# A six-layer local-attention block: the layer normalisation ahead of the MLP, from batches of four groups to a skewed pipeline of single groups, with work moved from ScalarE to POOL and VectorE

**Profiler page.** One profiled execution on the slowest core, in us unless ns is written; L12 is line 12 of the kernel. 1 busy time (PEld: TensorE's weight loads), 2 busy tenths in 40 slices (PEclk: granted clock), 3 DMA queues, 4 the chain that ended last, 5 costly groups with the idle time before them and its releaser, 6 DMA issues. The chain is left out here.

```text
span 7586.7 us, 243512 instructions
## 1 busy us (share of the span) xinstructions
PE 6405.2 (84%) x103081; PEld 3733.4 (49%) x103082; DVE 4128.8 (54%) x6547; ACT 3136.6 (41%) x5611; POOL 1355.9 (18%) x1171
## 2 busy tenths in 40 slices
PE   7998898676998899799889988997998777698676
PEld 3444665224664566366546645663665232354222
DVE  3444111665664566366546646663665465344776
ACT  4554333453444444444434444444444354222333
POOL 1322000002331233033213312330332000000111
PEclk9999898788999999899999999998999778798777
DMA  0000000001221222022112212220221000000000
GB/s 25 0 0 0 23 0 0 12 10 40 63 61 29 54 62 63 21 61 63 45 36 61 63 27 55 62 64 19 60 61 44 5 0 6 17 0 0 8 0 11
DMA packets 485793, 233.66 MB, mean 31 GB/s; under 512 B 101240, under 2 KB 478592, under 8 KB 484872
## 3 DMA queue, kind: packets, MB, share of 16 engines
q1 hardware_dynamic: 485648, 231.48, 12.4%
HBM read 35.46 MB, written 4.19 MB: 5 GB/s over the span
## 5 line engine op out<-in xcount | busy, mean ns | idle before, releaser
L1651 DVE TENSOR_TENSOR ffn_mn<-ffn_s_ps,ffn_tab 128x1024 f32<-128x1024 f32 x768 | 887.9, 1217 | 271.5 <-ACT ffn_sq L1512 271.4
L1618 POOL TENSOR_TENSOR ffn_qr<-ffn_mn 128x512 f32<-128x512 f32 x384 | 479.3, 1270 | 2283.8 <-PE ffn_s_ps L1351 2246.1
L1317 PE MATMUL ffn_s_ps<-ffn_xs,ffn_wp 128*128 (+1 forms) x1536 | 763.7, 643 | 123.0 <-ACT ffn_xs L1499 62.2
L1518 ACT ACTIVATE ffn_ot<-ffn_st_ps 128x512 f32<-128x512 f32 x384 | 210.7, 595 | 1078.2 <-PE ffn_st_ps L1374 1078.0
L1351 PE MATMUL ffn_s_ps<-ffn_kr,ffn_qr 32*32 32x64 f32 x49152 | 600.6, 229 | 62.6 <-issue 62.6
L1351 PEld LDWEIGHTS ffn_s_ps<-ffn_kr,ffn_qr 32*32 32x32 f32 x49152 | 540.7, 104 | 131.4 <-issue 110.4
L409 ACT ACTIVATE attn_e<-attn_st_ps 128x512 f32<-128x512 f32 x768 | 416.8, 594 | 375.7 <-PE attn_st_ps L329 372.7
L1669 DVE TENSOR_REDUCE ffn_mx<-ffn_s_ps 128x16 f32<-128x1024 f32 x192 | 235.1, 1225 | 580.2 <-PE ffn_s_ps L1351 580.2
L1317 PEld LDWEIGHTS ffn_s_ps<-ffn_xs,ffn_wp 128*128 128x128 f32 x1536 | 295.7, 203 | 499.5 <-issue 462.6
L1512 ACT ACTIVATE ffn_sq<-ffn_s_ps 128x1024 f32<-128x1024 f32 x384 | 393.4, 1026 | 323.4 <-PE ffn_s_ps L1317 323.2
L1008 PE MATMUL ffn_h_ps<-ffn_xs,ffn_w 128*128 128x512 f32 x1024 | 485.3, 621 | 33.6 <-ACT ffn_xs L1049 25.1
(11 more groups left out here) (260 smaller groups left out, 11060.3 us busy)
## 6 DMA issues: line engine op xcount, KB each, us to landing
ffn_vw<-ffn_vs SPq DMA_DIRECT2D x1152, 130.0 KB
ffn_vw<-ffn_vs SPq DMA_DIRECT2D x384, 65.0 KB
ffn_vw<-ffn_vs SPq DMA_DIRECT2D x384, 32.5 KB
ffn_wp<-f_wp SPq DMA_DIRECT2D x25, 384.0 KB, 3.1
ffn_w<-f_w SPq DMA_DIRECT2D x3, 2048.0 KB
ffn_wm<-f_wm SPq DMA_DIRECT2D x6, 580.5 KB, 3.7
ffn_wo<-f_wo SPq DMA_DIRECT2D x24, 128.0 KB, 2.0
x_res<-x_t SPq DMA_DIRECT2D x1, 2048.0 KB
```

The source lines that it names most:

```text
L1317: mm = pe.matmul(s_ps[:, 2 * a + z, :], w_qk[:, a, z, :], xs[:, at_group(g)], start=True, stop=True)
L1618: add = pool.tensor_tensor(dst, two(mn[:, a, 0, z, :]), two(mn[:, a, 1, 1 - z, :]), ALU.add)
L1651: op = ve.tensor_tensor(both(mn[:, a, k, :, :]), both(s_ps[:, 2 * a:2 * a + 2, :]), tab[:, a, k, :, :].unsqueeze(2).to_broadcast([128, 2, ...
```

**Starting point.**

| what | value |
|---|---|
| median of three runs | 7590.15 us |
| profiled execution, its own time | 7588.69 us |
| profiled execution, span | 7586.7 us |
| mean granted TensorE clock | 0.906 of full speed |
| PE busy | 6405.2 us (84%) |
| VectorE (DVE) busy | 4128.8 us (54%) |
| ScalarE (ACT) busy | 3136.6 us (41%) |
| POOL busy | 1355.9 us (18%) |

**Task.**

```python
def shift_tokens(t):
    a, s = jnp.split(t, 2, -1)
    s = jnp.pad(s, ((0, 0), (1, 0), (0, 0)))[:, :-1]
    return jnp.concatenate([a, s], -1)

def ffn_layer(x, g, bln, W1, b1, W2, b2):
    mu = x.mean(-1, keepdims=True)
    var = ((x - mu) ** 2).mean(-1, keepdims=True)
    xn = (x - mu) / jnp.sqrt(var + 1e-05) * g + bln
    hg = xn @ W1 + b1
    a, gate = jnp.split(hg, 2, -1)
    return a * jax.nn.gelu(gate, approximate=False) @ W2 + b2
...
for d in range(6):                 # DEPTH
    x = attn_layer(shift_tokens(x), ...) + x
    x = ffn_layer(shift_tokens(x), ...) + x
```

**Change tried.** The shift becomes two POOL copies a group instead of three ScalarE copies. Scale and bias become one VectorE tensor_scalar behind the multiply, instead of a ScalarE activation. The loops over batches become straight code over the eight groups: TensorE runs the mean three groups ahead of the variance, VectorE centres three groups ahead of the one that it normalises, and ScalarE goes Ln of g, square of g+2, Exp of g. Four buffers of each kind are reused group by group (g % 4) behind new waits; Ln writes into the tile of the inverse root, and Exp works in place there.

```diff
@@ -1446,14 +1446,17 @@
                 if not p and not a:
                     project_out(d, m - 2, u - 2)
 
-            def layer_norm(m, g2):
-
-                for k in range(LN_GROUPS):
-                    pe.wait_ge(sem["shifted"], START + m * LN_GROUPS + k + 1)
-                    pe.matmul(mean_ps[k], R["mean_w"][:, :], xs[:, at_group(g2 * LN_GROUPS + k)], start=True, stop=True).then_inc(sem["mean_done"], 1)
-                for k in range(LN_GROUPS):
-                    pe.wait_ge(sem["sqx_ready"], START + m * LN_GROUPS + k + 1)
-                    pe.matmul(var_ps[k], R["mean_w"][:, :], sqx[:, k, :], start=True, stop=True).then_inc(sem["var_done"], 1)
+            def mean(d, g):
+                pe.wait_ge(sem["shifted"], START + d * NG + g + 1)
+                if g >= 4:
+                    pe.wait_ge(sem["centred"], START + d * NG + g - 3)
+                pe.matmul(mean_ps[g % 4], R["mean_w"][:, :], xs[:, g * GT:(g + 1) * GT], start=True, stop=True).then_inc(sem["mean_done"], 1)
+
+            def variance(d, g):
+                pe.wait_ge(sem["sqx_ready"], START + d * NG + g + 1)
+                if g >= 4:
+                    pe.wait_ge(sem["ln_done"], START + d * NG + g - 3)
+                pe.matmul(var_ps[g % 4], R["mean_w"][:, :], sqx[:, g % 4, :], start=True, stop=True).then_inc(sem["var_done"], 1)
 
             banks = [st_ps[:, 0, :], st_ps[:, 1, :], o_ps[:, 0, :], s_ps[:, 2, :], s_ps[:, 3, :], o_ps[:, 1, :]]
 
@@ -1475,8 +1478,12 @@
 
             with pe.Fori(0, DEPTH) as d:
                 rounds(pe, d, attn)
-                with pe.Fori(0, NG // LN_GROUPS) as g2:
-                    layer_norm(d * (NG // LN_GROUPS) + g2, g2)
+                for g in range(3):
+                    mean(d, g)
+                for g in range(NG):
+                    variance(d, g)
+                    if g + 3 < NG:
+                        mean(d, g + 3)
                 pe.wait_ge(sem["mlp_w"], START + d * 16 + 16)
                 pe.wait_ge(sem["xg_ready"], START + d * NG + NG)
                 for i in range(3):
@@ -1555,23 +1562,21 @@
                     for g in ((2, 3), (4, 5, 6, 7))[m]:
                         shift(g, sem["xs_ready"])
 
-            def layer_norm(m, g2, d):
-
-                act.wait_ge(sem["centred"], START + m * LN_GROUPS)
-                for k in range(LN_GROUPS):
-                    shift(g2 * LN_GROUPS + k, sem["shifted"])
-                for k in range(LN_GROUPS):
-                    act.wait_ge(sem["centred"], START + m * LN_GROUPS + k + 1)
-                    act.activation(sqx[:, k, :], xc[:, k, :], ACT.Square).then_inc(sem["sqx_ready"], 1)
-                for k in range(LN_GROUPS):
-                    act.wait_ge(sem["var_done"], START + m * LN_GROUPS + k + 1)
-                    act.activation(sqx[:, k, :], var_ps[k], ACT.Ln, bias=R["eps"][:, :]).then_inc(sem["ln_done"], 1)
-                for k in range(LN_GROUPS):
-                    act.wait_ge(sem["ln_done"], START + m * LN_GROUPS + k + 1)
-                    act.activation(rstd[k], sqx[:, k, :], ACT.Exp, scale=-0.5).then_inc(sem["rstd_ready"], 1)
-                for k in range(LN_GROUPS):
-                    act.wait_ge(sem["xg_step"], START + m * LN_GROUPS + k + 1)
-                    act.activation(xg[:, bass.ds((g2 * LN_GROUPS + k) * GT, GT)], xc[:, k, :], ACT.Identity, scale=cols[:, 0:1], bias=cols[:, 1:2]).then_inc(sem["xg_ready"], 1)
+            def square_x(d, g):
+                act.wait_ge(sem["centred"], START + d * NG + g + 1)
+                if g >= 4:
+                    act.wait_ge(sem["var_done"], START + d * NG + g - 3)
+                act.activation(sqx[:, g % 4, :], xc[:, g % 4, :], ACT.Square).then_inc(sem["sqx_ready"], 1)
+
+            def log_var(d, g):
+                act.wait_ge(sem["var_done"], START + d * NG + g + 1)
+                if g >= 4:
+                    act.wait_ge(sem["xg_step"], START + d * NG + g - 3)
+                act.activation(rstd[g % 4], var_ps[g % 4], ACT.Ln, bias=R["eps"][:, :]).then_inc(sem["ln_done"], 1)
+
+            def inverse_root(d, g):
+                act.wait_ge(sem["ln_done"], START + d * NG + g + 1)
+                act.activation(rstd[g % 4], rstd[g % 4], ACT.Exp, scale=-0.5).then_inc(sem["rstd_ready"], 1)
 
             banks = [s_ps[:, 2, :], s_ps[:, 3, :], o_ps[:, 1, :]]
             with act.Fori(0, DEPTH) as d:
@@ -1580,10 +1585,13 @@
                 shift(0, sem["xs_ready"])
                 shift(1, sem["xs_ready"])
                 rounds(act, d, attn)
-                act.wait_ge(sem["y_added"], START + (d + 1) * UNITS)
-                act.wait_ge(sem["mlp_w"], START + d * 16 + 16)
-                with act.Fori(0, NG // LN_GROUPS) as g2:
-                    layer_norm(d * (NG // LN_GROUPS) + g2, g2, d)
+                square_x(d, 0)
+                square_x(d, 1)
+                for g in range(NG):
+                    log_var(d, g)
+                    if g + 2 < NG:
+                        square_x(d, g + 2)
+                    inverse_root(d, g)
                 act.preload_act_table_set(GELU)
                 with act.Fori(0, NG) as g:
                     n = d * NG + g
@@ -1625,8 +1633,17 @@
                     sums(u, 0)
                     sums(u, 1)
 
+            def shift(d, g):
+                at = slice(g * GT, (g + 1) * GT)
+                pool.tensor_copy(xs[0:64, at], y[0:64, at])
+                pool.tensor_copy(two(xs[64:128, at])[:, :, 1:SEQ], two(y[64:128, at])[:, :, 0:SEQ - 1]).then_inc(sem["shifted"], 1)
+
             with pool.Fori(0, DEPTH) as d:
                 rounds(pool, d, attn)
+                pool.wait_ge(sem["y_added"], START + (d + 1) * UNITS)
+                pool.sem_inc(sem["copy_begun"], 1)
+                for g in range(NG):
+                    shift(d, g)
 
         @block.vector
         def _(ve):
@@ -1703,14 +1720,18 @@
                 if not p and not a:
                     add_attn(u - 2, m - 2 - (UNITS - NG))
 
-            def layer_norm(m, g2):
-                for k in range(LN_GROUPS):
-                    ve.wait_ge(sem["mean_done"], START + m * LN_GROUPS + k + 1)
-                    ve.wait_ge(sem["xg_ready"], START + m * LN_GROUPS)
-                    ve.tensor_tensor(xc[:, k, :], xs[:, at_group(g2 * LN_GROUPS + k)], mean_ps[k], ALU.subtract).then_inc(sem["centred"], 1)
-                for k in range(LN_GROUPS):
-                    ve.wait_ge(sem["rstd_ready"], START + m * LN_GROUPS + k + 1)
-                    ve.tensor_tensor(xc[:, k, :], xc[:, k, :], rstd[k], ALU.mult).then_inc(sem["xg_step"], 1)
+            def centre(d, g):
+                ve.wait_ge(sem["mean_done"], START + d * NG + g + 1)
+                if g >= 4:
+                    ve.wait_ge(sem["xg_ready"], START + d * NG + g - 3)
+                    ve.wait_ge(sem["sqx_ready"], START + d * NG + g - 3)
+                ve.tensor_tensor(xc[:, g % 4, :], xs[:, g * GT:(g + 1) * GT], mean_ps[g % 4], ALU.subtract).then_inc(sem["centred"], 1)
+
+            def normalise(d, g):
+                ve.wait_ge(sem["rstd_ready"], START + d * NG + g + 1)
+                ve.tensor_tensor(xc[:, g % 4, :], xc[:, g % 4, :], rstd[g % 4], ALU.mult).then_inc(sem["xg_step"], 1)
+                ve.wait_ge(sem["xg_step"], START + d * NG + g + 1)
+                ve.tensor_scalar(xg[:, g * GT:(g + 1) * GT], xc[:, g % 4, :], cols[:, 0:1], cols[:, 1:2], ALU.mult, ALU.add).then_inc(sem["xg_ready"], 1)
 
             lin = [st_ps[:, 0, :], st_ps[:, 1, :], o_ps[:, 0, :]]
 
@@ -1729,8 +1750,13 @@
                 ve.wait_ge(sem["tab_ready"], START + d * 8 + 8)
                 rounds(ve, d, attn)
                 make_tables(d + 1)
-                with ve.Fori(0, NG // LN_GROUPS) as g2:
-                    layer_norm(d * (NG // LN_GROUPS) + g2, g2)
+                ve.wait_ge(sem["mlp_w"], START + d * 16 + 16)
+                for g in range(3):
+                    centre(d, g)
+                for g in range(NG):
+                    normalise(d, g)
+                    if g + 3 < NG:
+                        centre(d, g + 3)
                 for i in range(3):
                     hidden(d * NG, i)
                 with ve.Fori(1, NG) as g:
```

**Estimate beforehand.** ScalarE bounds the stretch before the MLP; afterwards an order of waits does. Per layer 10.1 + 16.0 + 2.6 + 1.4 gives 30.1 against 33.4 us: 3.3 saved, about 20 in all, so 7571 us, range 7555 to 7588.

**Outcome.** About level: a run takes 0.42% less time than it did.

The changed kernel takes 7561.73 us (median of six runs, 7548.69 to 7572.16) against 7592.17 us before (six runs, 7582.16 to 7602.56). The ratio is 0.9958, with a 95% interval of 0.9945 to 0.9972: about 0.4% faster, or 30.4 us.

A forecast was written before the change was run, and what follows sets the result against it.

The forecast's parts named there:

- two moves: Between attention and MLP, shift and scale-and-bias leave ScalarE; POOL's two copies feed TensorE about as fast as ScalarE's three.
- ring: Groups 1 to 5: each normalisation waits for the one before through multiply, scale, centring, square, exponential; 3.2 us a group.
- ScalarE sets the stretch before: From attention's last add to the MLP's first matmul, 33.4 us a layer, ScalarE works nearly back to back, others waiting.
- the 16.0 of the sum: Five turns of the 3.2 us cycle of waits add 16.0 us to a layer's forecast 30.1 us.
- The first multiply comes 10.1 us after the add: Start of the stretch: 12.4 us before, less about 2.3 us for one square and three logarithms, gives 10.1.
- Groups 6 and 7 and the end, 2.6 and 1.4 us: Last two groups, no longer waiting on a square, add 2.6 us; last multiply, scale and hand-over to TensorE 1.4.
- The denser pipeline might keep the clock up at the MLP's start: TensorE starts the MLP at the lower clock; keeping it up would gain up to 1.7 us a layer more.
- 20 us in all, 7571 us, most likely within 0.3%: Six layers at 3.3 us each; chances: within 0.3% 0.57, faster by over 0.3% 0.36, slower 0.07.
- It could end slower, at 34.6 us a layer: POOL's copies double beside VectorE's work, each turn takes 3.6 us; time about 7597 us; chance of slower 0.07.

**Why the prediction was right in its mechanism, and where its sizes were off.**

The main cause first. The kernel became faster because the token shift left ScalarE. With only the shift moved to POOL and the batches of four kept, the kernel took 7561.85 us, against 7561.73 us for the whole change and 7590.9 us for the kernel before (median of 19 runs). The prediction named two moves as what relieves ScalarE; this one is enough. The stretch between the attention's last add and the MLP, in the mean of six layers, fell from 33.7 us to 28.8 with the shift alone and to 29.2 with everything. The gain is in the second batch of four groups: POOL can shift it, and TensorE take its means, while ScalarE still finishes the first, so that the second batch took 12.6 us in the first layer where it had taken 16.6.

The other two parts bring nothing that can be measured beside it. With both moves in batches the kernel took 7562.36 us (29.6 us a layer), so scale and bias on VectorE gained nothing: from the second batch's first multiply to the MLP it took 4.47 us with them there and 4.49 with them on ScalarE. The skewed order (single groups, with centring three groups ahead), put on top of the moves, leaves the time where it was; alone, with shift and scaling on ScalarE, it took 7619.04 us and 36.0 us a layer, slower than before. That batches with the shift moved and the whole change end alike is a coincidence of two limits: two batches of 16.1 and 12.6 us there, a ring of 3.09 us a group here. With that ring opened, the skewed order took 7519.1 us; so it is the order as the change has it, and not every skewed order, that brings nothing.

Point by point:

- *ScalarE sets the stretch before.* Right: it was busy for 30.45 of 33.43 us in the first layer, and with the shift alone taken off it the stretch fell by 4.9 us in the mean.
- *Afterwards an order sets it, not a busy engine: multiply, scale, centring, square and exponential form a ring of 3.2 us.* Right. The trace after shows 3.09 us from multiply to multiply in a steady turn, with VectorE waiting 1.22 of it, and five turns took 15.6 us for the 16.0 of the sum. With the centring put one place earlier on VectorE the ring is gone: 1.96 us a group, 22.4 us a layer, 7519.1 us for the kernel.
- *The first multiply comes 10.1 us after the add.* This term was too large: it came at 9.28. The sum counted one square and three logarithms fewer on ScalarE, 2.3 us; the exponential in fact came 3.1 us sooner. From the first logarithm to the first exponential, with three logarithms fewer and one square more between them, it took 1.5 us less. The other 1.6 is a first logarithm that starts 7.5 us after the add and not 9.1. Before, it stood on ScalarE behind four squares, the last of which needed TensorE's fourth mean. Now two squares stand ahead of it, and it waits for the first variance, which stands on TensorE behind three means; the last two of these ran mostly at the lower clock, 1.2 GHz (four passes in 3.49 us at a granted 0.55).
- *Groups 6 and 7 and the end, 2.6 and 1.4 us.* A little too small: 4.4 us were measured. TensorE's last variance fell at the lower clock (two passes in 2.07 us at a granted 0.50, against 1.02 at full clock earlier in the stretch), and the last logarithm waited 0.41 us for it.
- *The denser pipeline might keep the clock up at the MLP's start, for up to 1.7 us a layer more.* It didn't: the MLP's first two passes took 2.04 us after and 2.05 before, both at a granted 0.50.
- *20 us in all, 7571 us, most likely within 0.3%.* The size was too small and the likeliest case was the wrong one. 30.4 us were measured (7561.73; ratio 0.9958, 0.9945 to 0.9972). For the first layer the sum gave 30.1 us and the trace 29.3, so 0.8 us a layer is the error of the terms above. The first layer also stood for all six: its stretch before was 33.43 us, their mean 33.70, and the slowest (34.22 and 34.30) had the lower granted clock, 0.76 and not 0.79. Together the stretches gave 26.8 us. The rest, 3.6 us, lies outside them (in the profiled pair 3.9 us came off after the last MLP and 1.4 us was lost elsewhere); no run here explains it.
- *It could end slower, at 34.6 us a layer, if POOL's copies doubled beside VectorE's work and a turn of the ring took 3.6 us.* They didn't: 0.65 and 0.63 us in the mean, and the turn took 3.09. Nor does the 34.6 come out of the turn: five turns of 3.6 add 2.0 us to the sum, 32.1 us, and the other 2.5 have no stated source. What did double was the time of VectorE's eight rotary tables (4.97 us, told below), which the prediction hadn't counted. They hold the first centring back to 2375.01, 2.2 us after the first mean is done (2371.68 + 1.13). By the trace this cost next to nothing: the first variance, which needs that centring's square, stands on TensorE behind the third mean, and that ended at 2376.50, about when the square was ready. No run moved the tables to try it.

**What to carry to other kernels.**

In a pipeline on engines that each run their instructions in order, follow the chain from one group to the next through all of the engines before counting busy time: here two exchanged calls were worth 43 us (7561.7 to 7519.1), more than the whole change. When a change has several parts, ask of each whether the engine that it relieves or loads ends a wait at that point; scale and bias went from ScalarE, where they cost nothing once the shift was gone, into the ring on VectorE, 0.55 us a turn. Work that only prepares the next batch, such as the shift, can go to an engine that is idle, so that it runs ahead; what it slows there has to be looked at too.

**What the runs showed of the hardware that was not expected.**

VectorE's eight table operations (SBUF to SBUF, 128x256) took 2.19 us before and 2.18 us with the skewed order alone (shift and scaling on ScalarE), where POOL is idle in the stretch, but 4.97 us in the changed kernel and 4.96 in the two runs with batches and POOL's shift. POOL's copies kept to 0.61 us meanwhile: each table operation came out at about the time of one copy. With VectorE's multiplies, which read two tensors from SBUF, both sides lost: four multiplies took 3.37 us beside POOL and 2.50 without, and the copies then took 0.96 and 0.98 us. Centrings, which read one operand from PSUM, were not slowed (1.27 us for two beside the copies, 2.48 for four without).

The Trainium skill, SBUF — State Buffer, section "Who interferes with whom", says that a VectorE instruction with two SBUF inputs contends with a GpSimd instruction that reads SBUF, and that one with at most one SBUF input, outside the two-port modes, does not. The multiplies (3.37 against 2.50 us) and the centrings (1.27 us for two) agree with it. The same section lists tensor_scalar among the operations that can enter a two-port mode; the tables, 4.97 us against 2.18, fit that, though no run shows the mode itself.
